# Wv applied in the first layer, and the attention maxima kept in PSUM banks

## What was changed

Wv is applied in the first layer: 24 matmuls a chunk from `h2t` and a split, scaled Wv (`wv_sp`) into the MLP's banks, rounded by ScalarE to `v_hi`, the rest by VectorE to `v_lo`; the DMA that stored the rows goes. Attention then needs no projection: VectorE divides the sums and adds x in `rows_out`. The running maximum lives in bank 6 (all but its last step), the spread maximum in bank 7, read there without a copy; `t_product` takes a turn in the ring of the two score banks. Some first-layer banks change places, and the loads of x and the stores of the result move between the adjacency loads.

```diff
 # first layer, VectorE, ScalarE, TensorE
+        def v_low(c):
+            dve.wait_ge(v_hi_done, c + 1)
+            k = bass.ds(c * TC, TC)
+            nc.vector.scalar_tensor_tensor(v_lo[:, k, :], mlp_ps[:, :, :], 1.0 / H_SCALE, v_hi[:, k, 0:D],
+                                           ALU.mult, ALU.subtract).then_inc(v_lo_done, 1)
 # VectorE's chunk
             if more:
                 thresholds(c + 1)
+            if not first:
+                v_low(c - 1)
+            if more:
                 transpose_chunk(c + 1)
...
+        def v_high(c):
+            act.wait_ge(v_done, c + 1)
+            nc.scalar.activation(v_hi[:, bass.ds(c * TC, TC), 0:D], mlp_ps[:, :, :], ACT.Copy, scale=1.0 / H_SCALE)\
+                .then_inc(v_hi_done, 1)
 # ScalarE's chunk
             if not first:
                 copy_h2t(c - 1)
+                v_high(c - 1)
             mlp_in(c)
...
         def mlp_down(c):
-                pe.wait_ge(x2_added, c)
+                pe.wait_ge(v_lo_done, c)
...
+        def v_product(c):
+            pe.wait_ge(h2_copied, DH * (c + 1))
+            for t in range(TC):
+                n = 0
+                for o in range(DH):
+                    for a, b in ((0, 0), (0, 1), (1, 0)):
+                        last = nc.tensor.matmul(mlp_ps[:, t, :], h2t[:, o, a, bass.ds(c * CH + t * P, P)],
+                                                wv_sp[:, o, b, :], start=(n == 0), stop=(n == 5))
+                        n += 1
+            last.then_inc(v_done, 1)
 # TensorE's chunk, V_AT = 28
+                if k == V_AT:
+                    v_product(c - 1)
...
-        def store_values(c):
-            sp.wait_ge(h2_hi, c + 1)
-            sp.wait_ge(h2_lo, c + 1)
-            sp.dma_start(v_hi[:, bass.ds(c * TC, TC), 0:D], h2_st[:, 0, :, :]).then_inc(v_stored, 16)
-            sp.dma_start(v_lo[:, bass.ds(c * TC, TC), :], h2_st[:, 1, :, :]).then_inc(v_stored, 16)
 # attention
-    pv_ps = [mem.banks[:, i, :] for i in (0, 1, 4, 5)]
-    qk_ps = [mem.banks[:, i, :] for i in (2, 3)]
-    m_ps = [mem.banks[:, i, :] for i in (6, 7)]
+    pv_ps = [mem.banks[:, i, :] for i in range(TC)]
+    qk_ps = [mem.banks[:, i, :] for i in (4, 5)]
+    max_ps = mem.banks[:, 6, :]
+    max_b = mem.banks[:, 7, :]
...
+    def turn(k):
+        return k + sum(at < k for at in T_AT)
+    def t_turn(h):
+        return turn(T_AT[h]) + 1
+    def t_bank(c, h):
+        return max_ps if is0(c) else qk_ps[t_turn(h) % QK_RING]
...
         def running_max(c, k):
+            into = s_max[:, :] if k == KT - 1 else max_ps
             if k == 0:
-                nc.vector.tensor_copy(s_max[:, :], s_all[:, 0, :]).then_inc(maxed, 1)
+                nc.vector.tensor_copy(into, s_all[:, 0, :]).then_inc(maxed, 1)
             else:
-                nc.vector.tensor_tensor(s_max[:, :], s_max[:, :], s_all[:, k, :], ALU.max).then_inc(maxed, 1)
+                nc.vector.tensor_tensor(into, s_all[:, k, :], max_ps, ALU.max).then_inc(maxed, 1)
...
-        def copy_max(c):
-            nc.vector.tensor_copy(max_b[:, :], m_ps[0][:, :]).then_inc(max_ready, 1)
...
         def shift(c, k):
+            if k == 0:
+                dve.wait_ge(max_bc, c + 1)
-            nc.vector.tensor_tensor(p_32[:, k % X_RING, :], s_all[:, k, :], max_b[:, :], ALU.subtract)\
+            nc.vector.tensor_tensor(p_32[:, k % X_RING, :], s_all[:, k, :], max_b, ALU.subtract)\
                 .then_inc(shifted, 1)
...
-        def sums(c):
-        def add_x2(c, t, bank=m_ps[1]):
+        def rows_out(c):
             dve.wait_ge(pv_done, KT * (c + 1))
...
+                last = nc.vector.tensor_scalar(r_sum[:, t, 0:1], pv_ps[t][:, D:D + 1], TINY, v_scale[:, 0:1],
+                                               ALU.max, ALU.mult)
...
+            for t in range(TC):
+                nc.vector.scalar_tensor_tensor(o_out[:, t, :], pv_ps[t][:, 0:D], r_sum[:, t, 1:2], x2_in[:, t, :],
+                                               ALU.mult, ALU.add).then_inc(out_ready, 1)
 # VectorE's chunk
                 if not first and k == 0:
-                    sums(c - 1)
+                    rows_out(c - 1)
...
 # TensorE
         def t_product(c, h):
+                pe.wait_ge(masked, KT * (c - 1) + T_AT[h])
-                    last = nc.tensor.matmul(m_ps[0][:, :], a_sp[:, o, s, h * P:(h + 1) * P],
+                    last = nc.tensor.matmul(t_bank(c, h), a_sp[:, o, s, h * P:(h + 1) * P],
...
-        def scores(c, k):
+        def scores(c, k, more2=True):
+            after = [h for h in range(DH) if t_turn(h) == turn(k) - QK_RING]
+            if after and more2:
+                pe.wait_ge(t_copied, DH * (c + 1) + after[0] + 1)
+            elif not (is0(c) and k < QK_RING):
+                pe.wait_ge(masked, KT * c + k - (1 if after or turn(k) - turn(k - 1) > 1 else QK_RING) + 1)
...
         def values(c, k):
-                pe.wait_ge(o_ready, TC * c)
+                pe.wait_ge(out_ready, TC * c)
...
-        def transpose_o(c, t, bank=m_ps[1]):
-        def project(c, t, bank=m_ps[1]):
...
```

More of the change, by code:

```diff
@@ L44 @@
 TR_H2_AT = [20, 23]
+V_AT = 28
 EARLY = 2
@@ L50 @@
 NEG_FLOOR = -5.0e29
-TINY = 1e-30
+TINY = 1e-20
 ST_RING, X_RING, QK_RING = 8, 8, 2
@@ L125, in __init__ @@
         self.exp_scale = self.sb("exp_scale", [P, 1], F32)
-        self.wvt = self.sb("wvt", [P, DH, D], F32)
+        self.wv_sp = self.sb("wv_sp", [P, DH, 2, D], F16)
+        self.v_scale = self.sb("v_scale", [P, 1], F32)
         self.big = self.sb("big", [P, self.BIG], U8)
@@ L216, in layer0 @@
     wq_sb, wk_sb, wv_sb, a_f = (act_t[:, i, :].rearrange("p (h d) -> p h d", h=DH) for i in range(4))
+    wvt_f = wq_sb
     b2_sb = hid_t[0:1, 0, 0:D]
     j_int = hid_t[:, 1, 0:KT].bitcast(I32)
-    a_abs = sb("a_abs", [P, 4], F32)
-    sc = sb("sc", [1, 4], F32)
+    a_abs = sb("a_abs", [P, 6], F32)
+    sc = sb("sc", [2, 6], F32)
     res_ps = mem.banks[:, 0:2, :]
-    hid_ps = mem.banks[:, 2:4, :]
-    mlp_ps = mem.banks[:, 4:6, :].rearrange("p b (t d) -> p (b t) d", d=D)
+    hid_ps = mem.banks[:, 4:6, :]
+    mlp_ps = mem.banks[:, 2:4, :].rearrange("p b (t d) -> p (b t) d", d=D)
     thr_ps = mem.banks[:, 6, :]
     tr_ps = mem.banks[:, 7, :].bitcast(F16).rearrange("p (s n) -> p s n", s=2)
[L228 to L231, removed]
+    a_ps = mem.banks[:, 4, :].rearrange("p (h d) -> p h d", h=DH)
+    wvt_ps = mem.banks[:, 5, :].rearrange("p (h d) -> p h d", h=DH)
+    m_ps = mem.banks[:, 2, 0:P + 2]
+    b2_ps = mem.banks[:, 3, 0:D]
     w_loaded = sem("mlp_weights_loaded")
@@ L253, in layer0 @@
     ln2_ready, h2_relu, h2_hi, h2_lo = sem("ln2_ready"), sem("h2_relu"), sem("h2_hi"), sem("h2_lo")
-    h2_tr, h2_copied, v_stored = sem("h2_tr"), sem("h2_copied"), sem("v_stored")
+    h2_tr, h2_copied = sem("h2_tr"), sem("h2_copied")
+    v_done, v_hi_done, v_lo_done = sem("v_done"), sem("v_hi_done"), sem("v_lo_done")
     def rows(t, c):
@@ L333, in chunk @@
             sp.dma_start(x_in[:, :, :], rows(x, c)).then_inc(xin_loaded, 16)
-            if not first:
-                store_values(c - 1)
             if more2:
@@ L361, in adjacency_read, with rows_stored @@
             sp.wait_ge(tile_read, TC * NC)
-        def values_stored():
-            store_values(NC - 1)
+        def rows_stored():
             sp.wait_ge(x2_stored, 16 * NC)
-            sp.wait_ge(v_stored, 32 * NC)
-        return adjacency_read, (lambda: finish_rows(NC - 1)), values_stored
+        return adjacency_read, (lambda: finish_rows(NC - 1)), rows_stored
     def pool(pool):
@@ L606, in vector @@
+        setup = Chain(dve, setup_chain, 9)
         setup.begin(0)
         def setup_max():
-            dve.wait_ge(a_copied, 1)
-            nc.vector.tensor_reduce(out=a_abs[:, 0:1], in_=a_f, axis=AX.XY, op=ALU.max,
-                                    apply_absolute_value=True).then_inc(max_ready, 1)
+            dve.wait_ge(a_copied, 2)
+            for i, weights in enumerate((a_f, wvt_f)):
+                nc.vector.tensor_reduce(out=a_abs[:, i:i + 1], in_=weights, axis=AX.XY, op=ALU.max,
+                                        apply_absolute_value=True).then_inc(max_ready, 1)
@@ L623, in setup_split @@
+            setup.then(nc.vector.tensor_scalar(sc[:, 0:1], sc[:, 0:1], 2.0 ** -40, 1.0 / 128, ALU.max, ALU.mult))
+            setup.then(nc.vector.reciprocal(sc[:, 1:2], sc[:, 0:1]))
+            setup.then(nc.vector.tensor_single_scalar(sc[:, 2:3].bitcast(U32), sc[:, 1:2].bitcast(U32), 0x7F800000,
+                                                      ALU.bitwise_and))
+            nc.vector.tensor_scalar(sc[:, 4:6], ident[0:2, 0:2], sc[:, 2:3], None, ALU.mult).then_inc(scale_ready, 1)
         def setup_split():
@@ L625, in setup_split @@
             dve.wait_ge(bc_done, 1)
-            setup.then(nc.vector.tensor_copy(a_abs[:, 2:3], m_ps[:, P:P + 1]))
-            setup.then(nc.vector.tensor_single_scalar(a_abs[:, 3:4], a_abs[:, 2:3], H_SCALE, ALU.mult))
```

(175 more changed lines are left out.)

35 lines of the change are left out of this document (9 added, 26 removed).

## The program it belongs to

```python
h = relu(layernorm(x))
idx = top_k(adj.astype(float32), 16)          # 16 neighbours of each row
hidden = h + sum(h[idx], axis=1) / 16
x = x + relu(hidden @ W1 + b1) @ W2 + b2      # first layer
h = relu(layernorm(x))
q, k, v = h @ Wq.T, h @ Wk.T, h @ Wv.T        # second layer
scores = where(adj.T, q @ k.T, -1e30)
attn = where(adj.T, softmax(scores, axis=1), 0)
return x + attn @ v
```

## The kernel as it stood

| | |
|---|---|
| time, median of 3 runs | 1296.68 us (1295.83 to 1297.95) |
| the profiled execution's span | 1294.8 us |
| PE busy | 1153.8 us (89%) |
| DVE busy | 1181.1 us (91%) |
| ACT busy | 648.0 us (50%) |
| POOL busy | 534.3 us (41%) |
| chain that ended last | PE 57%, DVE 23%, issue 13%, ACT 2%, DMA 2%, POOL 2% |
| PE / DVE busy in 820 to 920 us (attention) | 97.41 / 95.08 us of 100, granted clock 1.00 |
| PE / DVE busy in 0 to 460 us | 353.07 / 429.73 us of 460, granted clock 0.93 |
| last division of sums on the chain starts at | 1286.52 us |

### Profiler output for the unedited kernel

The page is one execution under the profiler, slowest core; times in us unless marked ns, Lnnn a source line. Parts: engine busy times, 40 slices in busy tenths (PEclk is TensorE's granted clock), DMA queues, the critical chain, the costliest instruction groups (busy, mean ns, idle before and its releaser), DMA issues.

```text
span 1294.8 us, 20924 instructions
## 1 busy us (share of the span) xinstructions
PE 1153.8 (89%) x6801; PEld 702.2 (54%) x6801; DVE 1181.1 (91%) x1701; ACT 648.0 (50%) x903; POOL 534.3 (41%) x419
## 2 busy tenths in 40 slices
PE   0668697987979899979999999999999999989988
PEld 0324253533535355436666666666666656656776
DVE  8998989999999973999999989989989989999894
ACT  5755452636355322225555555555555555455495
POOL 5424433527253320014444434434434434444386
PEclk9979898989989899999999999999999999999999
DMA  9965261634525020210000200100100100100101
GB/s 227 226 172 131 82 138 57 162 79 115 134 93 129 33 62 28 66 49 25 26 26 20 61 19 24 57 16 24 57 16 24 57 16 24 57 25 17 42 1 49
DMA packets 86366, 86.32 MB, mean 67 GB/s; under 512 B 3873, under 2 KB 78898, under 8 KB 86322
## 3 DMA queue, kind: packets, MB, share of 16 engines
q1 hardware_dynamic: 86322, 85.75, 25.3%
HBM read 68.96 MB, written 12.58 MB: 63 GB/s over the span
## 4 chain that ended last, share of the span: by engine, by line
PE 57%; DVE 23%; issue 13%; ACT 2%; DMA 2%; POOL 2%; DVEq 1%; SPq 0%; POOLq 0%; ACTq 0%
PE banks L1273 18%; PE banks L791 8%; PE banks L1285 7%; PE banks L1289 7%; PE banks L1287 7%; DVE small L558 6%; DVE small L1081 4%; DVE small L510 4%; PE banks L821 3%; PE banks L831 3%; PE banks L1319 2%; POOL small L1028 1%; DVE small L1107 1%; DMA adj_pair<-in_adj 1%; DVE adj_pair L1057 1%
## 5 line engine op out<-in xcount | busy, mean ns | idle before, releaser
L1028 POOL TENSOR_TENSOR small<-small 128x512 f16<-128x512 f32 x256 | 330.7, 1297 | 414.8 <-ACT small L1202 398.0
L1273 PE MATMUL banks<-small,h2t 128*128 128x512 f16 x1536 | 369.7, 380 | 19.9 <-DVE big L1069 17.8
L1196 ACT ACTIVATE small<-small,exp_bias,exp_scale 128x512 f32<-128x512 f32 x256 | 207.5, 811 | 266.8 <-DVE small L1107 266.8
L791 PE MATMUL banks<-small,big 128*128 128x512 f16 x1024 | 259.1, 409 | 64.0 <-DVE small L558 62.0
L1285 PE MATMUL banks<-v_hi,small 128*128 128x257 f16 x1024 | 280.7, 274 | 4.2 <-ACT rows_c L1210 3.6
L1289 PE MATMUL banks<-v_hi,small 128*128 128x257 f16 x1024 | 280.4, 274 | 0.0
L1287 PE MATMUL banks<-v_lo,small 128*128 128x256 f16 x1024 | 280.0, 273 | 0.0
L1081 DVE TENSOR_TENSOR small<-small,big 128x512 f32<-128x512 f32 x248 | 269.3, 1086 | 0.5
L1273 PEld LDWEIGHTS banks<-small,h2t 128*128 128x128 f16 x1536 | 147.9, 98 | 169.7 <-DVE big L1069 31.7
L1107 DVE TENSOR_TENSOR small<-big,small 128x512 f32<-128x512 f32 x256 | 230.3, 910 | 3.1 <-DVE small L1100 3.0
L558 DVE SCALAR_TENSOR_TENSOR small<-small,j_col,big 128x512 f16<-128x512 f32 x256 | 209.2, 877 | 16.5 <-ACT small L677 13.5
(11 more groups left out here) (126 smaller groups left out, 887.6 us busy)
## 6 DMA issues: line engine op xcount, KB each, us to landing
adj_pair<-in_adj SPq DMA_DIRECT2D x32, 512.0 KB, 3.5
big<-in_adj SPq DMA_DIRECT2D x32, 512.0 KB, 9.2
adj_pair<-in_adj SPq DMA_DIRECT2D x64, 256.0 KB, 2.7
h2t<-in_x SPq DMA_DIRECT2D x8, 512.0 KB, 10.0
h_scratch<-big SPq DMA_DIRECT2D x8, 512.0 KB, 7.3
small<-h_scratch SPq DMA_DIRECT2D x8, 512.0 KB, 11.8
rows_a<-in_x SPq DMA_DIRECT2D x8, 512.0 KB, 4.7
x_scratch<-rows_b SPq DMA_DIRECT2D x8, 512.0 KB, 3.2
```

The source lines that it names most:

```text
L791: last = nc.tensor.matmul(res_ps[:, h, :], h_j[:, k, s, h * P:(h + 1) * P], st[:, k % ST_RING, :], start=(k == 0 and s == 0), stop=False)
L1028: nc.gpsimd.tensor_tensor(p_lo[:, slot, :], p_32[:, slot, :], p_hi[:, slot, :], ALU.subtract)\
L1196: nc.scalar.activation(p_32[:, slot, :], p_32[:, slot, :], ACT.Exp, bias=exp_bias[:, :], scale=exp_scale[:, :])\
L1273: last = nc.tensor.matmul(qk_ps[k % QK_RING][:, :], h2t[:, h, s, k * P:(k + 1) * P], t_q[:, h, u, :], start=(n == 0), stop=(n == 5))
```

## On the chip

The kernel now needs 0.74% more time.

The changed kernel takes 1307.12 us (median of four runs, 1305.22 to 1309.42) against 1297.32 us for the kernel before, which is now the median of four runs: a ratio of 1.0074, interval 1.0056 to 1.0092. It is slower by about 10 us where 10 us less were forecast, and outside the range.

A forecast was written before the change was run, and what follows sets the result against it. Attention was taken as set by TensorE with VectorE nearly full, the first layer as VectorE 95% busy, waiting only for ScalarE's threshold copy. Sum: 1296.7 - 35 (attention) + 25 (first layer) = 1287 us, range 1266 to 1303.

The forecast's parts named there:

- First layer, +25 forecast: First layer: 22 us over seven chunks and 3 us of set-up make it 25 us longer.
- the loop's growth: First layer, from selection through TensorE to the next selection: 3.2 us more a chunk, 22 us over seven.
- the set-up: First layer: 3 us more, added to the 22 us over seven chunks.
- The product's 2.6 us on TensorE: First layer, before the residual is done: 24 added matmuls of 256 columns a chunk, 2.6 us, lying on the loop.
- Attention, -35 forecast: Attention: 22 us over six chunks, 2 us in the first, some 11 us in last chunk and tail; 35 us less.
- the last chunk with the tail: End of attention: last chunk, paced by GpSimd and ScalarE, and the tail without projection give some 11 us.
- the first chunk: Attention's first chunk: 2 us saved.
- The six chunks between: Attention: 3.6 us saved a chunk, 22 us over six.
- 4.3 us of TensorE's work off a chunk: Attention: TensorE loses the projection and transposes, 0.86 and about 0.22 us, four times a chunk.
- 1.1 us of waiting at its start: Attention, chunk start: third score tile waits for the second mask, 3.3 us against 2.2 us before.
- the 3.6 that it went on with: Attention: 3.6 us a chunk left as saving after the waiting at a chunk's start.
- The way to the other side: Attention: wait at each chunk's start eats 3.6 us in all seven chunks; tail's 11 against 25: 1310 us; slower 0.20.

## Review

### Why the prediction was wrong

The main cause of the slower time is one place in VectorE's order. The new pass that makes the low half of the values stood ahead of the block transposes, and there VectorE waited 26.5 us in five chunks, 5.3 us each, for ScalarE's high half, which waits for 24 matmuls that TensorE reaches late in its gather. All that follows, the transposes, the next adjacency loads, the next selection, came later by it. With this pass moved behind the transposes, and nothing else, the kernel took 1283.5 us in place of 1307.1: faster than before by 1.1%. That this is near the 1287 us that were forecast is luck: there the first layer cost 14.5 us where 25 were forecast, and attention gave 27.7 us where 35 were, and the two errors cancel.

**First layer, +25 forecast, +39.9 measured.** The step that failed is the size of the loop's growth, 3.2 us a chunk, 22 us over seven. The prediction named the wait for ScalarE, but had no term for it: it charged the longer path on TensorE and the pass on VectorE (2.6 and 1.2 us, which make 3.8; why 3.2 was taken is not said) as if the transposes went on underneath. They did not: VectorE, 95% busy in this stage before, stood before the pass until its operand came, and only then went on to the transposes. The seven steps grew by 32.5 us; with the pass behind the transposes they grew by 8.5 us. The rest of the term was the set-up: 3 us forecast, 7.4 us measured up to the first MLP. VectorE's extra work for a second weight put off the last selection, and with it TensorE's last matmuls of the gather by 4.5 us; from there to the first MLP TensorE ran at a low clock, 3.0 us more (last section). The same set-up cost 6.0 to 7.4 us in the four profiles that have it, and the old first layer itself came 2.0 us late in one profile, so of the excess over 3 us only a part is sure.

**The product's 2.6 us on TensorE.** The forecast put them on the loop. Done twice, they cost 2.7 us more a step, so a further product does lie there. The first one came cheaper: with the pass moved, a step grew by only 1.2 us over the kernel before. What gave the other 1.4 us back was not tried; the DMA stores of the values that went are a candidate. Nor was it shown whether the 1.2 us are the product's at all, since the pass on VectorE is as long.

**Attention, -35 forecast, -27.1 measured.** Most of the mechanism held. VectorE fell from 95% busy to about 76%, TensorE kept its 2.61 us from tile to tile, and the last chunk with the tail gave 11.6 us (11 forecast), the first chunk 2.2 (2 forecast). The six chunks between gave 18.1 us where 22 were forecast. The forecast took 4.3 us of TensorE's work off a chunk and added 1.1 us of waiting at its start, which leaves 3.2 us and not the 3.6 that it went on with. Measured, the wait hardly grew (2.6 us in a steady chunk, 2.4 before), and the sum had no term for what came behind it, a lower clock. In four of the five steady chunks (maximum 1 to 6) the granted clock of the ten us behind the stand was 0.83, and the chunk took 91.9 us; in the fifth, behind the same stand, it stayed at 1.00, and the chunk took 90.25 us. Before, it was 95.2 us. So the work that went was worth 4.95 us a chunk, and the clock took 1.7 us of it back (last section). Left out of the sum was also the start of attention, where the last chunk's product, rounding and low pass stand in line: 4.9 us, of which 1.2 us showed in the run without them too. Attention put behind the old first layer, without Wv, took 1264.6 us, 32 us under the kernel before: nearly the same saving without that start.

**The way to the other side.** The forecast saw it in attention, as a wait at each chunk's start that eats the saving, and gave 1310 us for it. The time came out near that figure for another reason: the loss stood in the first layer, and attention kept most of its saving. Spreading that piece of VectorE work over four tiles changed nothing (1309.1 us): the wait went from the scores to the first values. Whether a third score bank would remove it was not tried.

### What to carry to other kernels

Work added to the engine that sets the pace costs its length only if its operand is there when its turn comes; read from the other engines' order when that is, and put the work behind whatever needs no operand of theirs. Charge a new step at the wait it can meet, not at its own duration, and look at what stands behind it in the same queue, loads that it releases included. An operand moved to PSUM can take much off an engine: here it was most of the 156 us that VectorE lost. But where another engine leads, that is not the saving at the end: attention gave 27 us, and no run shows how much of it the work that left TensorE would have given alone.

### What the runs showed of the hardware

The running maximum with two SBUF operands, all its executions before (ns: least, median, most):

```profile
L1081 DVE TENSOR_TENSOR small<-small,big x248: 676/685/2074, 522.4 to 1224.1; 128x512 f32<-128x512 f32 x124
```

and in the changed kernel with one operand and the output in PSUM:

```profile
L1121 DVE TENSOR_TENSOR banks<-big,banks x240: 689/690/697, 563.6 to 1245.9; 128x512 f32<-128x512 f32 x120
```

Alone both cost the same; the spread up to 2074 ns was there only with two SBUF operands while GpSimd ran. Of the 248 executions before, the 133 beside which GpSimd did nothing took 680 to 690 ns, and all 108 that took over 720 ns overlapped an operation of GpSimd; in the changed kernel 195 of 248 overlapped one and took no longer for it. GpSimd's own operation fell from 1255 to 1161 ns as well (700 to 1200 us). The Trainium skill, page "SBUF — State Buffer", section "Who interferes with whom", says that a `tensor_tensor` with both inputs in SBUF contends with GpSimd's reads; the traces here agree.

The stand at a chunk's start can be paid twice. TensorE of the changed kernel around 1165 us (start, length, what, idle before), and the granted clock in three stretches of 10 us (window, length, PE busy, granted clock, DMA share, GB/s):

```profile
1169.25 2.30 PE L1280 MATMUL banks<-small,h2t 128*128 128x512 f16 x6 [3.78 <-DVE big L1108]
```

```profile
1150.00:1160.00 10.00, 10.00 (x82) 1.00 0.00 0
1160.00:1170.00 10.00, 6.22 (x42) 0.99 0.05 17
1170.00:1180.00 10.00, 9.14 (x38) 0.67 0.49 143
```

After 3.78 us without work the six score matmuls took 2.30 us, elsewhere 1.46, and the granted clock of the stretch was 0.67 in the mean, between its two levels of 1.2 and 2.4 GHz (0.50 and 1.00). From 620 to 1220 us it was 0.98, before 1.00. What this costs is read from two steady chunks of the changed kernel with the same stand, the first with the lower clock behind it and the second without:

```profile
711.43 5.75 PE L1280 MATMUL banks<-small,h2t 128*128 128x512 f16 x18 [2.59 <-DVE big L1108]
...
895.30 4.06 PE L1280 MATMUL banks<-small,h2t 128*128 128x512 f16 x18 [2.59 <-DVE big L1108]
```

```profile
711.00:721.00 10.00, 9.57 (x49) 0.83 0.54 158
895.00:905.00 10.00, 9.70 (x60) 1.00 0.52 157
```

The 18 score matmuls behind the stand took 1.69 us longer, and so did the chunk, 91.94 us against 90.25. The run with the new attention behind the old first layer shows the same: one of its five steady chunks took 90.25 us at a clock of 1.00, four took 91.9 us. What decides between the two was not tried. The same happened at the end of chunk 0's gather in the first layer. Before:

```profile
101.75 1.04 PE L791 MATMUL banks<-small,big 128*128 128x512 f16 x4 [0.41 <-DVE small L558]
...
103.69 1.07 PE L808 MATMUL banks<-sixteen_i,small 128*128 128x128 f16 x16
```

and in the changed kernel, where VectorE's longer set-up left TensorE idle for 2.84 us:

```profile
106.21 1.89 PE L806 MATMUL banks<-small,big 128*128 128x512 f16 x4 [2.84 <-DVE small L552]
...
109.84 1.89 PE L823 MATMUL banks<-sixteen_i,small 128*128 128x128 f16 x16
```

The same matmuls take nearly twice the time, on the way to the first MLP. The granted clock was 0.50 from 104 to 112 us, the lower of the two levels; in the kernel before it was 0.82 from 100 to 104 us and 1.00 from 104 to 107.
